# The parts of the first shift table copied by ScalarE, with its bias row added on TensorE

## What was changed

The bias row of the shift is loaded once, as one row of 512, into a corner of the early weights' tensor, in place of 32 copies in the shift table's first rows. TensorE multiplies it by a row of 32 ones into the first 32 partitions of the shift's bank (`start=True, stop=False`), ahead of the scale strips, and waits for both bias rows' loads before that; the first shift strip then adds to it (`start=False`). With the bias row in the bank, ScalarE copies the parts to SBUF with a plain copy, ahead of its first cut of the weights, and VectorE's addition is gone. TensorE's spreading of the shift waits for ScalarE's semaphore; the counts of `parts_ready` for the later tables are one lower. VectorE's first memset covers half as much.

```diff
@@ -54,7 +54,7 @@
         w1_hi, w1_lo = sb("w1_hi", [P, K, HID], F32R), sb("w1_lo", [P, K, HID], F32R)
         w2_hi, w2_lo = sb("w2_hi", [P, M, D], F32R), sb("w2_lo", [P, M, D], F32R)
 
-        with nc.sbuf_tensor("early", [P, 2 * K * D + P], F32) as first:
+        with nc.sbuf_tensor("early", [P, 2 * K * D + P + D], F32) as first:
             pass
         h_hi, h_lo = sb("h_hi", [P, M, W], F32R), sb("h_lo", [P, M, W], F32R)
         y_hi, y_lo = sb("y_hi", [P, K, W], F32R), sb("y_lo", [P, K, W], F32R)
@@ -72,6 +72,7 @@
 
         early = first[:, 0:2 * K * D].rearrange("p (i k n) -> p i k n", i=2, k=K)
         biases = first[0:2 * M, 2 * K * D:2 * K * D + P]
+        shift_row = first[0:1, 2 * K * D + P:2 * K * D + P + D]
         slot_no = finding[0:J, 0:SLOTS]
         in_col = finding[0:J, SLOTS:2 * SLOTS]
         col_hot = finding[0:J, 2 * SLOTS:3 * SLOTS]
@@ -84,7 +85,7 @@
         cond_sb, silu_sb = whole[0:B, 0, :], whole[0:B, 1, :]
         siluT, spread = sb("siluT", [P, K, B]), sb("spread", [P, P])
         ident = sb("ident", [P, P])[:, :]
-        one = sb("one", [P, 1])
+        one, ones_row = sb("one", [P, 1]), sb("ones_row", [1, B])
         b1_all = sb("b1_all", [P, 2 * M])
         b1_b, b1_a = b1_all[:, 0:M], b1_all[:, M:2 * M]
         mask_u8 = sb("mask_u8", [P, C], mask.dtype)
@@ -147,6 +148,7 @@
         centred, x3_fixed = sem("centred"), sem("x3_fixed")
         so_copied, so_turned = sem("so_copied"), sem("so_turned")
         spread_ready, parts_done, parts_ready = sem("spread_ready"), sem("parts_done"), sem("parts_ready")
+        ones_ready, shift_parts_ready = sem("ones_ready"), sem("shift_parts_ready")
 
         class Pipe:
 
@@ -413,7 +415,7 @@
                 act.dma_start(biases[M + HALF:2 * M, :], bwd_b1.rearrange("(m p) -> m p", p=P)).then_inc(b1_in, DMA)
             act.wait_ge(first_zeroed, 1)
             act.dma_start(scale_b[0:B, :], to_rows(ffada_b[D:2 * D])).then_inc(first_rows_in, DMA)
-            act.dma_start(shift_b[0:B, :], to_rows(ffada_b[0:D])).then_inc(first_rows_in, DMA)
+            act.dma_start(shift_row, ffada_b[0:D].rearrange("(o d) -> o d", o=1)).then_inc(first_rows_in, DMA)
 
             def load_table(func):
 
@@ -448,6 +450,8 @@
                     between(m)
 
             load_table(ACT.Gelu_apprx_tanh)
+            act.wait_ge(parts_done, 2)
+            cut(whole[:, 1, :], ps_x[1][:, :]).then_inc(shift_parts_ready, 1)
             act.wait_ge(w1_in[0], DMA)
             cut_w1(0)
             cut_w1(1)
@@ -541,7 +545,8 @@
                 ins.then_inc(dve_step, 1)
                 dve.wait_ge(dve_step, steps[0])
 
-            nc.vector.memset(table_b[:, 0:2, :], 0.0).then_inc(first_zeroed, 1)
+            nc.vector.memset(table_b[:, 0:1, :], 0.0).then_inc(first_zeroed, 1)
+            nc.vector.memset(ones_row[:, :], 1.0).then_inc(ones_ready, 1)
             nc.vector.memset(one[:, :], 1.0)
             nc.vector.memset(ones, 1.0)
 
@@ -672,8 +677,6 @@
                 dve.wait_ge(centred, j + 1)
                 nc.vector.scalar_tensor_tensor(out=xhat[:, j, :], in0=ps_x[0][:, :], scalar=1.0, in1=xhat[:, j, :],
                                                op0=ALU.add, op1=ALU.mult).then_inc(b.scaled, 1)
-            dve.wait_ge(parts_done, 2)
-            add_parts(1, ps_x[1], shift_b)
             dve.wait_ge(b.scaled, J)
             for k in range(K):
                 dve.wait_ge(first_done, 2 if k == 0 else 3)
@@ -881,12 +884,12 @@
                              ).then_inc(ranks_ps, 1)
             idle_matmuls(10)
 
-            def strips(to, of, arrived):
+            def strips(to, of, arrived, biased=False):
 
                 for k in range(K):
                     if k % 2 == 0:
                         pe.wait_ge(arrived[k // 2], DMA)
-                    last = nc.tensor.matmul(to[B * k:B * k + B, :], siluT[:, k, :], of[:, k, :], start=True, stop=True,
+                    last = nc.tensor.matmul(to[B * k:B * k + B, :], siluT[:, k, :], of[:, k, :], start=not (biased and k == 0), stop=True,
                                             tile_position=(0, B * k))
                 last.then_inc(parts_done, 1)
 
@@ -894,6 +897,9 @@
 
                 return nc.tensor.matmul(to, spread[:, :], whole[:, i % 2, part], start=True, stop=True)
 
+            pe.wait_ge(ones_ready, 1)
+            pe.wait_ge(first_rows_in, 2 * DMA)
+            nc.tensor.matmul(ps_x[1][0:B, :], ones_row[:, :], shift_row, start=True, stop=False, tile_position=(0, 0))
             strips(ps_x[0], early[:, 0, :, :], early_in[0:2])
             pe.wait_ge(b1_in, 3 * DMA)
             pe.wait_ge(over_ready, 1)
@@ -902,9 +908,9 @@
             pe.wait_ge(parts_ready, 1)
             spread_parts(0, ps_x[0][:, :]).then_inc(first_done, 1)
             idle_matmuls(2)
-            strips(ps_x[1], early[:, 1, :, :], early_in[2:4])
+            strips(ps_x[1], early[:, 1, :, :], early_in[2:4], True)
             idle_matmuls(2)
-            pe.wait_ge(parts_ready, 2)
+            pe.wait_ge(shift_parts_ready, 1)
             pe.wait_ge(b1_ready, 1)
             spread_parts(1, ps_h[1][:, 0:P], slice(0, P)).then_inc(first_done, 1)
             spread_parts(1, ps_x[1][:, :]).then_inc(first_done, 1)
@@ -986,7 +992,7 @@
                 strips(third_banks[i], thirds[i], (third_in[i], third_in[i]))
 
             def later_table(i):
-                pe.wait_ge(parts_ready, 3 + i)
+                pe.wait_ge(parts_ready, 2 + i)
                 spread_parts(i, third_banks[i][:, :]).then_inc(mods_done, 1)
 
             later_strips(0)
```

## The computation

```python
B, L, D = 32, 512, 512          # x: (32, 512, 512), cond t: (32, 512), float32
def _layernorm(x):
    mu = jnp.mean(x, axis=-1, keepdims=True)
    var = jnp.mean(jnp.square(x - mu), axis=-1, keepdims=True)
    return (x - mu) / jnp.sqrt(var + 1e-6)

m = mask[:, :, None]
emb = silu(t) @ ada_w + ada_b
shift, scale, gate_msa = jnp.split(emb, 3, axis=1)
norm = jnp.where(m, _layernorm(x) * (1.0 + scale[:, None]) + shift[:, None], 0.0)
fwd = gelu(norm @ ssm_w1 + ssm_b1) @ ssm_w2 + ssm_b2
bwd = gelu(norm @ bwd_w1 + bwd_b1) @ bwd_w2 + bwd_b2      # flips cancel
x = x + gate_msa[:, None] * jnp.where(m, fwd + bwd, 0.0)
ff_ada = silu(t) @ ffada_w + ffada_b
shift_mlp, scale_mlp, gate_mlp = jnp.split(ff_ada, 3, axis=1)
ff_norm = _layernorm(x) * (1.0 + scale_mlp[:, None]) + shift_mlp[:, None]
h = gelu_tanh(ff_norm @ ff_w1 + ff_b1)                   # 512 -> 1024
return x + gate_mlp[:, None] * (h @ ff_w2 + ff_b2)       # 1024 -> 512
```

## Baseline

| | |
|---|---|
| median of 3 executions | 257.15 us (256.54 to 257.39) |
| the profiled execution's own time | 257.12 us |
| its span, slowest core (core 5) | 255.3 us (cores 251.4 to 255.3) |
| mean granted TensorE clock | 0.989 to 1.000 |
| PE busy | 238.2 us, 93% |
| DVE busy | 133.9 us, 52% |
| ACT busy | 86.4 us, 34% |
| POOL busy | 65.3 us, 26% |
| chain that ended last | PE 78%, DMA 9%, DVE 8%, POOL 2% |

### Profiler output for the unedited kernel

The page is one execution under the profiler, slowest core; times in us unless marked ns, Lnnn a source line. Parts: engine busy times, 40 slices in busy tenths (PEclk is TensorE's granted clock), DMA queues, the critical chain, the costliest instruction groups (busy, mean ns, idle before and its releaser), DMA issues.

```text
span 255.3 us, 3068 instructions; the slowest of 8 cores (251.4 to 255.3 us)
## 1 busy us (share of the span) xinstructions
PE 238.2 (93%) x1195; PEld 193.8 (76%) x1195; DVE 133.9 (52%) x243; ACT 86.4 (34%) x148; POOL 65.3 (26%) x64
## 2 busy tenths in 40 slices
PE   5868999999769999999999899999999999999992
PEld 4627788458557888887789899888888888888892
DVE  6778244527992962296227713434897264226231
ACT  2206868330001234541118953335401124450000
POOL 5204789502030050018007984032030000000000
PEclk9999999999997999999999999999999999999999
DMA  6999999797300357000040160022000004000211
GB/s 104 290 345 316 268 351 317 212 268 236 126 0 3 137 201 248 3 0 0 15 150 1 82 252 0 0 98 80 0 0 0 3 0 166 0 3 3 81 42 49
DMA packets 11924, 28.39 MB, mean 111 GB/s; under 512 B 1111, under 2 KB 2407, under 8 KB 10880
## 3 DMA queue, kind: packets, MB, share of 16 engines
q1 hardware_dynamic: 11216, 26.81, 32.5%
q0 software_dynamic: 512, 1.12, 1.7%
q10 hardware_dynamic: 176, 0.21, 0.2%
HBM read 22.82 MB, written 5.83 MB: 112 GB/s over the span
## 4 chain that ended last, share of the span: by engine, by line
PE 78%; DMA 9%; DVE 8%; POOL 2%; issue 1%; SPq 1%; ACT 0%; DVEq 0%; ACTq 0%
PE ps_h L951 11%; PE ps_h L953 11%; PE ps_h L952 11%; PE ps_o L959 10%; PE ps_o L961 9%; PE ps_o L960 9%; DMA x_sb<-in_x 4%; DMA early<-in_L_cond_ffada_w 4%; DVE stats L559 2%; PE ps_x L925 2%; PE ps_o L1036 2%; PE ps_o L1037 1%; PE ps_o L1038 1%; PE ps_h L1022 1%; PE ps_h L1024 1%
## 5 line engine op out<-in xcount | busy, mean ns | idle before, releaser
L592 DVE TENSOR_TENSOR h_lo<-whole,h_hi 128x512 fp32r<-128x512 f32 (+1 forms) x40 | 29.1, 727 | 59.1 <-ACT h_hi L446 59.0
L959 PE MATMUL ps_o<-w_hi,h_hi 128*128 128x512 f32 (+1 forms) x128 | 51.4, 401 | 0.0
L951 PE MATMUL ps_h<-y_hi,w_hi 128*128 128x512 f32 x128 | 50.1, 392 | 0.0
L953 PE MATMUL ps_h<-y_hi,w_lo 128*128 128x512 f32 x128 | 49.9, 389 | 0.0
L961 PE MATMUL ps_o<-w_hi,h_lo 128*128 128x512 f32 (+1 forms) x128 | 49.8, 389 | 0.0
L952 PE MATMUL ps_h<-y_lo,w_hi 128*128 128x512 f32 x128 | 49.8, 389 | 0.0
L960 PE MATMUL ps_o<-w_lo,h_hi 128*128 128x512 f32 (+1 forms) x128 | 49.7, 388 | 0.0
L445 ACT ACTIVATE whole<-ps_h,b_all 128x512 f32<-128x512 f32 (+1 forms) x40 | 26.1, 652 | 57.1 <-PE ps_h L953 49.0
L961 PEld LDWEIGHTS ps_o<-w_hi,h_lo 128*128 128x128 f32 x128 | 24.4, 191 | 5.1
L959 PEld LDWEIGHTS ps_o<-w_hi,h_hi 128*128 128x128 f32 x128 | 24.5, 191 | 4.9 <-issue 0.2
L424 ACT ACTIVATE y_hi<-ps_x 128x512 fp32r<-128x512 f32 (+1 forms) x16 | 8.8, 549 | 57.3 <-PE ps_x L925 44.1
(11 more groups left out here) (143 smaller groups left out, 307.8 us busy)
## 6 DMA issues: line engine op xcount, KB each, us to landing
raw<-in_L_cond_ff_w SPq DMA_DIRECT2D x3, 1024.0 KB, 15.0
x_sb<-in_x SPq DMA_DIRECT2D x3, 1024.0 KB, 6.1
out<-x_sb SPq DMA_DIRECT2D x3, 1024.0 KB, 4.2
early<-in_L_cond_ffada_w SPq DMA_DIRECT2D x4, 512.0 KB, 11.3
raw<-in_L_cond_ada_w SPq DMA_DIRECT2D x2, 1024.0 KB, 12.8
raw<-in_L_cond_ssm_w SPq DMA_DIRECT2D x2, 1024.0 KB, 11.9
raw<-in_L_cond_bwd_w SPq DMA_DIRECT2D x2, 1024.0 KB, 9.5
x_sb<-in_x SPq DMA_DIRECT2D x2, 512.0 KB, 7.2
```

Source lines behind the costliest of these rows:

```text
L592: nc.vector.tensor_tensor(h_lo[:, m, 0:width], whole[:, m % 2, 0:width], h_hi[:, m, 0:width].bitcast(F32), ALU.subtract).then_inc(pipe.h_l ...
L951: nc.tensor.matmul(to, cut_hi, hi, start=(k == 0), stop=False)
L953: last = nc.tensor.matmul(to, cut_lo, hi, start=False, stop=(k == K - 1))
L959: nc.tensor.matmul(to, hi, w2_hi[:, m, part], start=(m == 0), stop=False)
```

## A guess before measuring

The prediction took the chain to the first tile's first layer as the bound: 1.1 us gained by the hand-over, 0.3 us lost to the wait, 0.8 us in sum, lasting to the end. Predicted 256.3 us, range 255.6 to 257.2.

## On the chip

Slower: a run takes 0.76% more time than it did.

Over 20 runs each, the changed kernel took 259.34 us (median; 257.22 to 260.64) and the kernel before 257.25 us: 1.0076 times as long, 95% interval 1.0058 to 1.0093. It is slower by about 2 us. The ratio leaves out one slow run of the kernel before, at 283.6 us.

What follows compares the result with a forecast made beforehand.

Steps and rivals of the forecast that it cites:

- the first tile's chain: Weights, scale strips, spreading, VectorE's multiplications, sum on the shift's parts, its spreading and addition bound the kernel up to the first layer.
- the gain of the hand-over: Shift's parts: ScalarE copies them at 18.14 us, so VectorE's addition starts at about 19.35, not 20.46; 1.1 us gained.
- the price of the new wait: Head of the scale strips: bias rows land at about 13.24 us, strips end at about 14.9, not 14.64; 0.3 us lost.
- the gain lasts: From first tile to the end: the 0.8 us was expected to last, as the second tile's load follows the first layer.
- The one-row matmul, at most 0.5 us: Ahead of the scale strips: TensorE's matmul of the bias row was put at 0.5 us at most.
- The way in which the prediction saw a slower time: Bias row lands a microsecond or more later, strips and first tile slip, about 258.0 us; slower had chance 0.08.

## Review

### Why the prediction was wrong

It forecast 256.3 us (255.6 to 257.2); the kernel took 259.34, on the other side of the kernel before (257.25). Whether the first tile's chain sets the time was right, and so was the gain of the hand-over; what failed is the price of the new wait.

**The main cause.** The change makes TensorE wait, ahead of the scale strips, for the shift's bias row; the wait ends at 12.2 to 13.0 us. TensorE stands for 1.0 to 1.8 us there with nothing to do, and its clock is then at 1.2 in place of 2.4 GHz for work that the first tile waits for: on all eight cores the spreading of the scale takes 2.04 or 2.05 us in place of 1.10, and the shift strips behind it take 1.3 to 1.9 us, on seven of the cores in place of 1.06 or 1.07. That wait alone, put into the kernel before with nothing else of the change, made it 1.0079 times as long (1.0045 to 1.0113); the whole change made it 1.0076 (1.0058 to 1.0093). With the wait and the one-row matmul moved behind the scale strips, the kernel took 0.9965 of the time before (0.9945 to 0.9985). With seven more idle matmuls ahead of the wait, which keep TensorE at work, it took 0.9978 (0.995 to 1.0006), and the spreading was slow only on the two cores where TensorE still stood for 1.3 and 1.4 us. In the profiles of the kernel before and of the runs without a wait at the head it was slow on no core.

**The chain through the first tile: right.** The prediction said that the tables of the first tile bound the kernel there, and that what moves VectorE's addition of the shift moves the load of the second tile. On core 5 the addition came 3.35 us later (23.81 after, 20.46 before) and the load 3.3 us later (51.49 and 48.17), still on the chain.

**The hand-over to ScalarE gains 1.1 us: right, at 1.0.** With the one-row matmul out of the way, the addition started at 19.46 us on core 5, and with that matmul left out at 19.34; it was 20.46 before. Counted from the start of the scale's spreading, both came 1.0 us sooner (3.85 us in place of 4.86). ScalarE's first weight cut slipped from 18.65 to 18.70. These runs also bear out that the gain lasts: 0.9965 and 0.9976 of the time before.

**The price of the new wait, 0.3 us: the step that failed.** The prediction counted the wait as time on a chain: the row lands at 13.24 us, one matmul of at most 0.5 us and four strips of 1.07 follow, and the strips end at 14.9 in place of 14.6. (Its terms add up to 14.8.) As a delay that wasn't bad: where more idle matmuls kept the clock up, the strips ended 0.1 to 0.9 us later than before. On cores 4 and 7, where the matmuls right after the wait still ran at full speed (1.01 and 1.06 to 1.07 us), the strips ended at 14.5 us, when they had ended at 14.6 to 14.7 in the kernel before. What was left out is that the durations, 1.07 us for the strips and 1.10 for the spreading, hold only at TensorE's higher clock, and that the wait could bring the clock down. Even on cores 4 and 7 the spreading then took 2.05 us, and the first layer started 1.3 us later than before, although the hand-over had gained its 1.0 us. Read the times side by side: from the start of the scale's spreading to VectorE's addition of the shift passed 6.08 us after the change on core 5 (17.73 to 23.81) and 6.09 on core 0 (15.71 to 21.80), but 3.85 with the wait out of the way (15.61 to 19.46) and 4.86 in the kernel before (15.60 to 20.46). So the hand-over gave 1.0 us there and the clock took 2.2. On cores 1 and 5 it took more: by their durations the clock was low there through the ten idle matmuls ahead of the wait already (4.64 us for the ten, against 3.86 to 4.61 on the other six). In the kernel before these took 4.64 us on core 1 too, and it then did its first strips at 11.44 us at full speed, 1.05 us for four instructions; after the change no work followed at that point, and on both cores the one-row matmul and the strips took 1.88 and 1.94 us, so that the spreading started 2.1 us late on core 5. Sum for core 5: 2.1 + 2.2 - 1.0 = 3.3 us. A clock that has not risen is seen without the new wait at the head, too, but on one core only: with wait and one-row matmul just ahead of the shift strips, core 3 stood 0.78 us for the weights, and its eight scale strip instructions took 3.68 us.

**The one-row matmul, at most 0.5 us: mis-sized.** It took 1.01 to 1.04 us at full clock, as long as four strips side by side. At the head this cost little by itself, as the row was there at 12.2 to 13.0 us and the last scale strips of the kernel before started at 13.0 to 13.6. But with matmul and wait standing just ahead of the shift strips the addition started at 20.57 us, and the kernel took 1.0001 of the time before (0.9978 to 1.0023): this one term eats the gain if it lies on the chain.

**The way in which the prediction saw a slower time** was a bias row that lands a microsecond later. It landed at 12.88 us on core 5, 0.36 earlier than the 13.24 of the rows that it replaced. The time was lost although the data came sooner.

The Trainium skill, page "TensorE: Matmul & The Clock Gate", section "Loop structure matters more than you think", names long waits for transfers between matmuls as what makes TensorE go cold. The trace of the changed kernel agrees, on core 6 for one:

```profile
12.22 1.01 PE L902 MATMUL ps_x<-early,ones_row 1*32 1x512 f32 x2 [1.48 <-DMA early<-in_L_cond_ffada_b]
13.16 1.83 PE L892 MATMUL ps_x<-early,siluT 128*32 128x512 f32 x8
...
15.95 2.04 PE L898 MATMUL ps_x<-whole,spread 128*128 128x512 f32 x2 [0.74 <-DVE whole L668]
```

Behind a wait of 1.48 us the one-row matmul still ran at full speed, the strips took 1.83 us, where the prediction had kept 1.07, and the spreading 2.04; the granted clock was 0.50 from 14 to 20 us.

What stays open, first: which part of the wait brings the clock down. The length of one stand doesn't tell it: in the kernel before TensorE stood 1.22 us ahead of the last scale strips on core 5 and stayed at full speed, after the change it stood 1.13 us on core 7 and the clock fell. The wait does two things at once, as it also puts all four scale strips behind it, where the first two started at 10.8 to 11.8 us before and broke up the standing. The two weren't tried apart. The second open end: the end came about 2 us later at the median, while the first layer started 1.3 to 2.0 us later on six cores and 3.0 to 3.4 on cores 1 and 5. How each core's part is lessened or added to in the second tile, where its load took 7.5 to 11.0 us after the change and 8.8 to 11.1 before, wasn't tried apart.

### What to carry to other kernels

Before you put a wait at the head of a run of matmuls, ask how long TensorE then stands and what work the wait holds back, and price all that follows at both clocks: on the two cores where the wait delayed the strips by nothing, the first layer still came 1.3 us later. Put a matmul with a new input where its input has long landed and where the engine waits anyway; in the time in which VectorE summed the scale parts it cost at most 0.1 us, just ahead of the shift strips 1.0 us. A matmul with one row isn't cheap: take its duration from one with as many columns, and a group of strips that run side by side is no measure for a single one.

### What the runs showed of the hardware that was not expected

The clock falls late. With seven more idle matmuls ahead of the wait, TensorE on core 4 still stood for 1.39 us, then did the one-row matmul and the strips at full speed (1.01 and 1.07 us), and only the spreading, 3 us after the wait, took 2.05. Between them TensorE stood another 0.81 us for VectorE; the kernel before has that stand too (0.79 to 0.86 us), and its spreading took 1.10. So the slow instructions aren't always those next to the wait, and the profile's releasers don't point there.

The granted clock can hide it. On core 5 the changed kernel shows these stretches (stretch, its length, PE busy and its instructions, granted clock, DMA share, GB/s):

```profile
14.00:16.00 2.00, 2.00 (x10) 1.00 1.00 279
...
18.00:20.00 2.00, 2.00 (x5) 1.00 1.04 349
```

The clock stands at 1.00 there, and yet the strips took 1.94 us and the spreading 2.04, as on the cores that show 0.50 (1.94 and 2.05 on core 0). Core 1 is the same. So is core 3 of the run with the wait and the one-row matmul just ahead of the shift strips: its eight scale strip instructions took 3.68 us at a granted clock of 1.00. The durations of matmuls of one shape, laid side by side, tell it where the granted clock doesn't. The Trainium skill, page "TensorE: Matmul & The Clock Gate", section "Seeing it yourself", warns that the recorded clock events have been seen to be unreliable on this chip; these cores agree with that.
